# Four heads' values product with ones columns in layer 0's attention

**Profiler page.** One profiled execution on the slowest core, in us unless ns is written; L12 is line 12 of the kernel. 1 busy time (PEld: TensorE's weight loads), 2 busy tenths in 40 slices (PEclk: granted clock), 3 DMA queues, 4 the chain that ended last, 5 costly groups with the idle time before them and its releaser, 6 DMA issues.

```text
span 1602.9 us, 24969 instructions
## 1 busy us (share of the span) xinstructions
PE 1344.2 (84%) x6392; PEld 774.8 (48%) x6392; DVE 884.7 (55%) x1886; ACT 772.3 (48%) x1778; POOL 369.0 (23%) x524
## 2 busy tenths in 40 slices
PE   5199869996998898898999699997999799716996
PEld 3054544553455444544555355643556355504785
DVE  4087338625861684376746576385755676275340
ACT  2187438544843782256635476255644576101321
POOL 1153215223512450041102211050112311000322
PEclk9599979997999898999999799998999999856999
DMA  6800260053008002053000800054000900220643
GB/s 227 99 1 0 60 60 0 0 86 33 0 0 112 7 0 81 0 97 62 0 0 17 168 0 0 0 99 85 0 0 0 184 1 0 94 77 16 192 136 77
DMA packets 70434, 83.21 MB, mean 52 GB/s; under 512 B 4498, under 2 KB 65762, under 8 KB 69988
## 3 DMA queue, kind: packets, MB, share of 16 engines
q1 hardware_dynamic: 66852, 76.18, 23.4%
q0 software_dynamic: 3520, 6.37, 1.8%
HBM read 44.71 MB, written 12.65 MB: 36 GB/s over the span
## 4 chain that ended last, share of the span: by engine, by line
PE 68%; issue 11%; DVE 6%; ACT 5%; DMA 5%; SPq 3%; POOL 1%; DVEq 0%; ACTq 0%; POOLq 0%
PE PS L403 14%; PE PS L420 14%; PE PS L734 6%; PE PS L591 4%; PE PS L1082 4%; PE PS L391 4%; PE PS L1064 3%; PE PS L393 3%; PE PS L678 3%; PE PS L388 3%; PE PS L684 3%; ACT ring L474 3%; DMA k_stack<-pen_rows 2%; PE PS L722 2%; SPq L836 2%
## 5 line engine op out<-in xcount | busy, mean ns | idle before, releaser
L403 PEld LDWEIGHTS PS<-ident,ring 128*128 128x128 f32 x2048 | 231.1, 144 | 149.9 <-issue 71.0
L403 PE MATMUL PS<-ident,ring 128*128 128x128 f32 x2048 | 283.3, 283 | 13.2 <-ACT ring L474 9.9
L474 ACT ACTIVATE ring<-ring,negmax 128x512 f32<-128x512 f32 x256 | 182.2, 714 | 123.6 <-DVE negmax L507 123.0
L507 DVE CUSTOM_DVE_ANT_0 ring<-PS,kl_stack 128x512 f32<-128x512 f32 x256 | 165.5, 685 | 97.8 <-PE PS L388 97.3
L474 ACT ACTIVATE ring<-PS,negmax 128x512 f32<-128x512 f32 x256 | 174.2, 685 | 69.0 <-DVE negmax L513 54.1
L513 DVE TENSOR_REDUCE negmax<-PS 128x1 f32<-128x512 f32 x256 | 164.7, 682 | 59.6 <-PE PS L393 59.5
L391 PE MATMUL PS<-k_stack,q_stack 128*128 (+1 forms) x256 | 103.4, 404 | 41.5 <-ACT ring L474 21.1
L388 PE MATMUL PS<-k_stack,q_stack 97*128 (+1 forms) x256 | 77.9, 413 | 71.3 <-DMA k_stack<-pen_rows 68.0
L420 PE MATMUL PS<-ring,v_now 128*32 128x512 f32 (+1 forms) x512 | 136.4, 611 | 0.0
L550 POOL TENSOR_SCALAR kl_stack<-vals,scale_now 128x2048 f32<-128x2048 f32 x64 | 126.3, 1974 | 13.2 <-POOL scale_now L548 13.2
L734 PE MATMUL PS<-wq1buf,hT 128*128 128x512 f32 x256 | 120.6, 602 | 1.0 <-ACT hT L257 1.0
(11 more groups left out here) (161 smaller groups left out, 2131.1 us busy)
## 6 DMA issues: line engine op xcount, KB each, us to landing
q_stack<-ring SPq DMA_DIRECT2D x16, 512.0 KB, 8.2
k_stack<-ring SPq DMA_DIRECT2D x32, 256.0 KB, 7.4
kl_stack<-ring SPq DMA_DIRECT2D x32, 256.0 KB, 8.1
qk_parts<-ring SPq DMA_DIRECT2D x12, 512.0 KB, 2.9
q_stack<-qk_parts SPq DMA_DIRECT2D x24, 256.0 KB, 14.2
k_stack<-qk_parts SPq DMA_DIRECT2D x24, 256.0 KB, 15.9
q_stack<-in_L_cond_fc1s SPq DMA_DIRECT2D x4, 1024.0 KB, 5.1
q_stack<-in_L_cond_fc2s SPq DMA_DIRECT2D x4, 1024.0 KB, 8.0
```

What stands on the lines that cost most here:

```text
L403: mm = nc.tensor.transpose(PS[:, 4 + kt % 2, qq * P:(qq + 1) * P], probs[s.last_slot % 2][:, qq * L + kt * P:qq * L + (kt + 1) * P], ident ...
L474: nc.scalar.activation(p, p if k == 0 else PS[:, q, :], ACT.Exp, bias=negmax[:, s.slot % 2, q:q + 1], scale=(-1.0, 1.0)[k], accum_out=rsum ...
L507: nc.vector.tensor_tensor_reduce(probs[par][:, q * L:(q + 1) * L], PS[:, q, :], bias_ring[:, par * RB + q * L:par * RB + (q + 1) * L], -1. ...
```

**Old kernel.**

| what | value |
|---|---|
| time, median of 3 (lowest, highest) | 1604.32 us (1604.16, 1606.64) |
| span of the profiled execution | 1602.9 us |
| busy: PE, DVE, ACT, POOL | 84%, 55%, 48%, 23% |
| stretch 87 to 167 us (layer 0's attention, first sequence): PE, DVE, ACT, POOL busy | 77.44, 59.84, 57.38, 33.46 of 80 us |
| granted TensorE clock in that stretch | 1.00 |

**Computes.**

```python
qkv = (h @ Wqkv).reshape(B, L, 3, H, hd)          # B 4, L 512, H 16, hd 16
scores = jnp.einsum('bhqd,bhkd->bhqk', q, k) / np.sqrt(hd).astype(np.float32)
scores = scores - torus_dist[:, None, :, :] * torus_scale[None, :, None, None]
scores = jnp.where(pad, NEG_INF, scores)
attn = jax.nn.softmax(scores, axis=-1)
out = jnp.einsum('bhqk,bhkd->bhqd', attn, v)
out = jnp.transpose(out, (0, 2, 1, 3)).reshape(B, L, D)
x = x + out @ Wout
```

**Change tried.** Layer 0's attention gets functions of its own, written out without device loops. Values stand in a tile with 32 columns a head: 16 values and 16 ones, so that the product's rows hold the row sums too; the exponential no longer sums. Four heads are multiplied at once into four column strips. The probabilities go through three banks (4, 5, 7) into six slots instead of four. The product is copied out, turned in its own bank 6, divided by the sums with queries on the partitions, and, when two groups are done, turned back for the projection, which now contracts two full tiles. ScalarE takes nine of a group's 16 copies. Wout of layer 0 is loaded in one piece; Wout of layer 1 is loaded after layer 0's last values product, since its buffer is a slot.

```diff
+        VW = 2 * HD0
+        vaug = vals_flat[:, 0:QT * H * VW].rearrange("p (q h w) -> p q h w", q=QT, h=H)
+        probsT0 = [ring[:, 2 * RB:3 * RB], ring[:, 3 * RB:4 * RB], wq1buf[:, 0:RB], wq1buf[:, RB:2 * RB],
+                   wq1buf[:, 2 * RB:3 * RB], wout1_flat[:, 0:RB]]
+        TURN0 = (4, 5, 7)
+        COPY0_ACT = [(0, 2), (0, 2), (0, 2, 3), (0, 2)]
+        def attn0_pe(b):
...
+            def turn_probs(t, kt):
+                n = b * H + t
+                if kt == 0:
+                    nc.tensor.wait_ge(a.ex, (n + 1) * QT)
+                use, r = divmod(n * QT + kt, 3)
+                if use > 0:
+                    nc.tensor.wait_ge(a.free[r], use)
+                for q in range(QT):
+                    mm = nc.tensor.transpose(PS[:, TURN0[r], q * P:(q + 1) * P],
+                                             probs[n % 2][:, q * L + kt * P:q * L + (kt + 1) * P], ident[:, :])
+                mm.then_inc(a.t, 1)
+            def weigh_values(gr, kt):
...
+                for h in range(4):
+                    mm = nc.tensor.matmul(PS[h * VW:(h + 1) * VW, 6, :], vaug[:, kt, 4 * gr + h, :],
+                                          probsT0[(n + h) % SLOTS0][:, kt * L:(kt + 1) * L],
+                                          start=(kt == 0), stop=(kt == QT - 1))
+                if kt == QT - 1:
+                    mm.then_inc(a.pv, 1)
+            def turn_out(gr):
...
+                for q in range(QT):
+                    mm = nc.tensor.transpose(PS[:, 6, q * P:(q + 1) * P], oraw[:, q * P:(q + 1) * P], ident[:, :])
+                mm.then_inc(a.ot, 1)
+            def turn_normed(c):
+                nc.tensor.wait_ge(a.on, b * GROUPS + 2 * c + 2)
+                for q in range(QT):
+                    mm = nc.tensor.transpose(PS[:, 6, q * P:(q + 1) * P], onorm[:, q, c * P:(c + 1) * P], ident[:, :])
+                mm.then_inc(a.ct, 1)
+            for t in range(H + 1):
+                gr, j = t // 4 - 1, t % 4
+                if t < H:
+                    scores(t)
+                if j == 3 and gr >= 0:
+                    turn_out(gr)
+                if j == 0 and gr == 2:
+                    turn_normed(0)
+                if t >= 1:
+                    turn_probs(t - 1, 0)
+                    turn_probs(t - 1, 1)
+                if gr >= 0 and j in (1, 2):
+                    weigh_values(gr, (1, 3)[j - 1])
+                if t >= 1:
+                    turn_probs(t - 1, 2)
+                    turn_probs(t - 1, 3)
+                if gr >= 0 and j in (0, 1):
+                    weigh_values(gr, (0, 2)[j])
+            for kt in range(1, QT):
+                weigh_values(GROUPS - 1, kt)
+            turn_out(GROUPS - 1)
+            turn_normed(1)
...
+        def attn0_act(b):
...
+                nc.scalar.activation(p, p, ACT.Exp, bias=negmax[:, n % 2, q:q + 1], scale=-1.0).then_inc(a.ex, 1)
...
+                nc.scalar.activation(oraw, PS[:, 6, :], ACT.Copy).then_inc(a.raw, 1)
...
+                nc.scalar.activation(oT0[:, c, :], PS[:, 6, :], ACT.Copy).then_inc(a.o, 1)
...
+        def attn0_dve(b):
...
+            for t in range(H + 1):
+                gr, j = t // 4 - 1, t % 4
+                mine = [kt for kt in (1, 3) if t >= 1 and kt not in COPY0_ACT[(t - 1) % 4]]
+                if t < H:
+                    maximum(t, 0)
+                    maximum(t, 1)
+                if 1 in mine:
+                    evac0(nc.vector, b, t - 1, 1)
+                if t < H:
+                    maximum(t, 2)
+                if j == 3 and gr >= 0:
+                    normalise(gr)
+                if t < H:
+                    maximum(t, 3)
+                if 3 in mine:
+                    evac0(nc.vector, b, t - 1, 3)
+            normalise(GROUPS - 1)
...
         def out_pe(k, b):
             a = at[k]
-            jt, w = ((JT0, wout0), (JT, wout1))[k]
+            jt, o, w = ((C, oT0, wout0), (JT, oT, wout1))[k]
...
             def layer0(b, ahead):
...
-                attn_pe(0, b)
+                attn0_pe(b)
                 out_pe(0, b)
...
-            over_sequences(pe, layer0)
+            for b in range(B):
+                layer0(b, b + 1 < B)
```

More of the change, by code:

```diff
@@ L62, in cond_seq_kernel @@
         wqkv0, wout0, w1, w2 = [w0buf[:, w_at[k]:w_at[k + 1]].rearrange("p (c n) -> p c n", c=c)
-                                for k, c in enumerate((C, JT0, C, FT))]
+                                for k, c in enumerate((C, C, C, FT))]
         wq1buf = sb("wq1buf", [P, C * 3 * W1V])
@@ L80, in cond_seq_kernel @@
         k16 = k_stack[:, :, :].bitcast(fp16)
-        vals = [vals_flat[:, 0:QT * w].rearrange("p (q w) -> p q w", q=QT) for w in (D, W1V)]
+        vals = vals_flat[:, 0:QT * W1V].rearrange("p (q w) -> p q w", q=QT)
+        VW = 2 * HD0
+        vaug = vals_flat[:, 0:QT * H * VW].rearrange("p (q h w) -> p q h w", q=QT, h=H)
         dist = vals_flat[:, QT * W1V - QT * L:QT * W1V]
@@ L89, in cond_seq_kernel @@
         probs = [ring[:, r * RB:(r + 1) * RB] for r in (0, 1)]
[L91 to L97, removed]
+        wout1_flat = wout1[:, :, :].rearrange("p j d -> p (j d)")
+        probsT0 = [ring[:, 2 * RB:3 * RB], ring[:, 3 * RB:4 * RB], wq1buf[:, 0:RB], wq1buf[:, RB:2 * RB],
+                   wq1buf[:, 2 * RB:3 * RB], wout1_flat[:, 0:RB]]
+        SLOTS0 = len(probsT0)
+        probsT1 = [ring[:, 2 * RB:3 * RB], ring[:, 3 * RB:4 * RB], w0buf[:, 0:RB], w0buf[:, RB:2 * RB]]
+        sum_rep, sum_T = [w0buf[:, 2 * RB + QT * D + d:2 * RB + QT * D + d + CH] for d in (0, CH)]
+        v_heads = v_now[:, 0:4 * QT * HD1].rearrange("p (h q w) -> p h q w", h=4, q=QT)
         split0 = [ring[:, r * RB // 2:(r + 1) * RB // 2].bitcast(bf16)
@@ L258, in norm_act, with __init__ @@
                                      scale=gain[n][:, c, bass.ds(b, 1)]).then_inc(s.hT, 1)
-        class Attn:
+        class Attn0:
+            def __init__(self, name):
+                self.bias = sem(name + "_bias")
+                self.s = sem(name + "_scores")
+                self.mx = sem(name + "_max")
+                self.ex = sem(name + "_exp")
+                self.t = sem(name + "_probsT")
+                self.free = [sem(f"{name}_evac_{k}") for k in range(3)]
+                self.pv = sem(name + "_pv")
+                self.raw = sem(name + "_pv_sbuf")
+                self.ot = sem(name + "_outT")
+                self.rec = sem(name + "_rsum")
+                self.on = sem(name + "_normed")
+                self.ct = sem(name + "_normedT")
+                self.o = sem(name + "_out")
+                self.stack = sem(name + "_stack")
+                self.qk = sem(name + "_qk")
+                self.v = sem(name + "_v")
+                self.vs = sem(name + "_v_sbuf")
+                self.pr = sem(name + "_proj")
+                self.xa = sem(name + "_x_added")
+        class Attn1:
             def __init__(self, name):
@@ L296, in credits, with __init__ @@
         def credits(eng, which):
[L297 to L312, removed]
+            a = at[1]
+            if which == "pe":
+                eng.sem_inc(a.t, CS)
+                eng.sem_inc(a.pv, C2)
+                eng.sem_inc(a.rt, C1)
+            if which == "act":
+                eng.sem_inc(a.ex, CS)
+                eng.sem_inc(a.ea, CE)
+                eng.sem_inc(a.re, C1)
+            if which == "dve":
+                eng.sem_inc(a.mx, CS)
+                eng.sem_inc(a.ed, CE)
+                eng.sem_inc(a.o, C1)
+                eng.sem_inc(a.ri, C2)
+            if which == "pool":
+                eng.sem_inc(a.rep, C2)
         class Step:
-            def __init__(self, k, b, g, j):
+            def __init__(self, b, g, j):
                 t_ = 4 * g + j
@@ L340, in __init__ @@
                 self.inv_slot = (j - 2) % 4
[L342 to L348, removed]
+                per = PAIRS
+                rt_local, nm_local = half(4), half(5)
+                rt_here, nm_here = j % 2 == 0, j % 2 == 1
@@ L355, in __init__, with heads @@
-                self.pv_tile = b * per + (self.pv_local if k == 1 else
-                                          (g + ((j - (3 if j % 2 else 4)) // 4)))
+                self.rt_pairs = b * PAIRS + half(4) + 1
+                self.norm_pairs = b * PAIRS + half(5) + 1
+                self.pv_tile = b * per + self.pv_local
         def ordered(text):
             return [(w.rstrip("0123"), int(w[-1]) if w[-1].isdigit() else 0) for w in text.split()]
-        def heads(eng, k, b, work):
+        def heads(eng, b, work):
@@ L375, in cond_seq_kernel @@
[L375 to L380, removed]
+                work(Step(b, H // 4, j))
+        PE_ORDER = ordered("score0 score1 sums score2 turn0 turn1 score3 values0 turn2 turn3 values1")
+        ACT_ORDER = ordered("exp0 copy0 exp1 sums copy2 exp2 exp3")
+        DVE_ORDER = ordered("normalise max0 max1 inverse copy1 max2 max3 copy3")
@@ L382, in step, with attn1_pe @@
+        def attn1_pe(b):
```

(219 more changed lines are left out.)

114 lines of the change are left out of this document (45 added, 69 removed).

**Estimate beforehand.** The prediction took TensorE to set the pace in layer 0's attention. Heads' steps 51 us plus projections 14 minus tails 11 gave 54 us less: 1550 us, range 1528 to 1588.

**Outcome.** The edit saved 2.5% of the run time.

The changed kernel takes 1565.1 us (1564.43 to 1566.82, 4 runs) against 1604.9 us for the kernel before on the same chip: a ratio of 0.9751, 95% interval 0.9737 to 0.9765. It is faster by 40 us; 54 were forecast.

A forecast was written before the change was run, and what follows sets the result against it.

The forecast's parts named there:

- 51 us from the heads' steps: Layer 0's attention: 0.8 us less per head, over 64 heads, gives 51 us less.
- Four heads' product in the 1.05 us of a pair's: Layer 0's values product: four heads side by side take a pair's 1.05 us, about 1 us less per head.
- 4.2 us a head instead of 4.99: Layer 0's attention: TensorE needs about 4.05 us, a loop about 3.9; with values falling unevenly, 4.2 a head, 0.8 less.
- The tail (last head's scores to the projection) gives back 2 to 3 us per sequence: End of each layer 0 sequence: serial products, copies, turns and normalising cost some 2 to 3 us, 11 in all.
- The projection gives 14 us: Layer 0's output projection, 7.17 us per sequence, has half the products: 3.5 us less, 14 over four sequences.
- Layer 1 in no term of the sum: The sum counted only layer 0's heads, output projections and tails; it gave layer 1 no gain or loss.
- Slower at about 1612 us if strips run two at a time: Strongest contrary case: layer 0's values product stays at 2 us a key tile, bunching and tail outweigh projection; slower, chance 0.07.

**Why the prediction was right, and where its sum was not.**

The kernel became 40 us faster (ratio 0.9751, interval 0.9737 to 0.9765), where 54 was predicted. The main cause is the one forecast: the values product of four heads runs in four column strips at once. With the product run over two strips at a time again, and everything else of the change kept, the kernel took 1606.15 us instead of 1565.1, level with the kernel before (ratio 0.9999, interval 0.9988 to 1.001).

The forecast added 51 us from the heads' steps and 14 from the output projections and took off 11 for the sequences' tails. Measured over four sequences, the heads' steps (first head's scores to last head's) gave 25.2, the projections 9.5, and the tails cost 11.7. The rest of the 39.9 us of the profiled executions was in no term: 11.7 in layer 1, 2.2 before the first scores, about 3 between these stretches.

**Four heads' product in the 1.05 us of a pair's: right.** Four heads' instructions start within 0.01 us and a key tile of four heads takes 1.00 us, as a pair's did. The Trainium skill, "TensorE: Matmul & The Clock Gate", section "Measured speedup vs the span model", gives 2.38 times for three column strips packed together. No run here packs three; this trace shows four strips in the time of two.

**4.2 us a head instead of 4.99: too low, the step that failed.** It measured 4.70 (18.81 us for four heads). The work was right: 4.05 us of TensorE a head were forecast and 4.11 measured. The idle time was not: 0.15 a head were allowed for values falling unevenly, and 0.59 measured. In the whole first attention TensorE's work fell from 84.27 to 72.37 us and its idle time rose from 3.6 to 13.0. The sum counted two steps as limited by their work that were limited by order: the output's turn stood in front of the next probabilities and waited 1.1 us for ScalarE's copy, which made VectorE late; its division, placed before the last maximum, made scores and exponentials later still (0.84 and 0.36 us). With the turn put behind two tiles of probabilities and the division behind the maximum, the kernel took 1548.25 us, 17 less, at 4.44 us a head (four heads from 101.76 to 119.54); this order was a cause, and not the only one. Most of the waiting then left is for ScalarE's exponentials (7.1 us in the first attention); ScalarE is busy without a gap in the step where its copies gather, which no run changed.

**The tail (last head's scores to the projection) gives back 2 to 3 us per sequence: right in size, in part by luck.** It takes 17.65 instead of 14.89 us in the first sequence. The forecast named its serial pieces, among them a copy, a division and a copy; TensorE waits 0.72, 0.81 and 0.69 us for them. It did not have the wait of 2.48 us for the last exponentials, nor the sixteen turns behind it at a lower clock, 3.39 instead of 2.00 us.

**The projection gives 14 us: too high, 9.5.** It has half the products and took 3.72 instead of 7.17 us in the first sequence but 5.1 to 5.2 in the other three, at a granted clock of 0.74 in the second. The sum had taken the price at the full clock, and the clock fell at the end of each sequence. TensorE's idle wait there is not enough to explain that: with the product over two strips at a time, the first tail had the same wait of 2.48 us, the turns behind it took 2.06, and the projection took 3.72 in all four sequences. What decides it stays open.

**Layer 1 in no term of the sum: wrong, 11.7 us in the kernel's favour, by luck.** Its code is the same, but before, ScalarE waited for code at both returns of layer 1's loop, about 6 us twice each time, with one instruction packet of the DMA queues in each wait; after the change it did not. With 165 increments of an unused semaphore put into ScalarE's program, so that the loop began exactly 512 instructions further on than in the kernel before, waits and packets came back and the kernel took 1577.4 us, 12.3 more (10 by the ratios to the kernel before). The Trainium skill, "Runtime: NRT & Kernel Launch", section "Instruction fetch mechanics", says that a taken branch to a page outside the window held by the engine makes it wait for a fetch. The waits in the trace, with the packets in them, agree; why the loop's position brings them or not is shown by no run. Without this windfall the forecast would have missed by twice as much: the change's own work is worth about 28 us.

**Slower at about 1612 us if strips run two at a time: close.** With the product made to run so, the kernel took 1606.15 us, with layer 1's 12 us in it; without them it would be near 1618. At the end of each sequence that run still had four strips in flight.

**What to carry to other kernels.**

Narrow products of fp32 are worth gathering into four column strips, if the engine that they free is the one that sets the pace; what then decides is the order of the small pieces: a turn that waits for a copy belongs behind work that is ready, and a division that nobody needs yet behind the maximum that the next engine waits for. Compare the stretches that a change did not touch as well: a loop whose code moved can gain or lose a per cent, and only an experiment that moves the code alone keeps that apart from the change.

**What the runs showed of the hardware that was not expected.**

ScalarE's waits for code at a loop's return were long, 5.9 to 6.4 us each, while the DMA queues moved about 220 GB/s in the same stretch, and 165 more instructions ahead of the loop brought them back after the change had taken them away. How the position decides was not tried further.

TensorE's clock fell between its two levels within one kernel's tail: after 2.48 us of idleness sixteen turns took 3.39 instead of 2.00 us at a granted clock of 0.55 (mostly 1.2 GHz), and the next product was at 1.00 (2.4 GHz) again. Idleness of that length alone does not bring the fall: with the values product over two strips at a time, the same wait of 2.48 us was followed by the same turns in 2.06 us at 1.00. In the kernel before, whose first tail had shorter waits, the clock there stayed at 1.00 too.
